# GpSimd instead of TensorE for the sums of one key form

## The chip, the cores and the metric

The kernel runs on one core of a Trainium2 chip. A core has TensorE (PE: matrix products from SBUF into PSUM; PEld is its weight load), VectorE (DVE), ScalarE (ACT), GpSimd (POOL) and SyncE (SP), which issues nearly all DMAs here. Each engine works through its own list of instructions in order and waits on semaphores; an instruction that waits holds up all that stand behind it on the same engine. The metric is the device time of the core in microseconds; smaller is better.

## The reference

One layer of attention over 4096 rows of width 256, with a mask of 4096 x 4096, one global key and one key of the row itself. What matters here is the part below; its products and its softmax over 4096 keys are nearly all of the work.

```python
h = jnp.maximum(_layernorm(x, axis=-1), 0.0)
lQ = masked_x @ Wlq
lK = h @ Wlk
lV = h @ Wlv + blv
local_scores = lQ @ lK.T * scale
local_scores = jnp.where(adj_matrix, local_scores, jnp.float32(-1000000000.0))
max_score = jnp.maximum(jnp.max(local_scores, axis=1, keepdims=True), jnp.maximum(global_scores, es))
le = jnp.exp(local_scores - max_score)
denom = jnp.sum(le, axis=-1, keepdims=True) + ge + ee
res = le / denom @ lV + ge / denom * gV + ee / denom * eV
return x + jnp.maximum(res, masked_x)
```

## The kernel before

**Split numbers.** Every float32 operand of a large product is kept as the sum of two float16 halves (high and low), and a product is made of three float16 products: low by high, high by low, high by high (`product`, lines 1028 to 1031).

**Tiling.** The query rows form 16 pairs of tiles of 128; the keys form four groups of 1024, each of two blocks of 512. A period p is one pair by one group: n = p // 4 is the pair, g = p % 4 the group, and there are 64 periods. A unit u = 2p + t is one tile (t = 0 or 1) of a period: 128 by 1024 scores. Periods 0 to 11 make the scores in the classic way, with eight split products (`classic`). Periods 12 to 63 make them by a scheme of Winograd's kind with seven (`p1` to `p7`), in which sums of the query forms (S1 to S4) meet sums of the key blocks. The key forms are T1, T2 and T4, kept in `hW`, and T3, which is written over the keys of each group's second block: `plain(g, 0, 1, hl)` in `hT`. T3 is the second block's columns of half 1 less those of half 0, each the sum of its high and low parts. T1, T2 and T4 are made on GpSimd in periods up to 9 (`keys_t1`, `keys_t2`, `keys_t4`, by `forms` and `split`), T3 on TensorE, ScalarE and DVE in periods 10 to 12. Only `p7` reads T3.

**The order of the work** is written out by hand, engine by engine, in one loop over p for each. TensorE in period p makes the scores of p, and between their products it multiplies the turned probabilities of units 2p-13 and 2p-12 with the values (`p_times_v`). In the mixed periods the order is p1(p), p7(p-1), p5(p), p6(p), p4(p-1), p2(p), p3(p).

A score bank in PSUM is freed by DVE: the out blocks (`out11`, `out12`, `out21`, `out22`, all on line 1522) add the mask's bias to it, take the row maxima and write the scores to `s32`, a ring of five periods; in mixed periods `add11`, `add12` and `add22` (lines 1553, 1559, 1565) first add a partial product to the bias. out11 uses ps_w, out12 ps_v, the others ps_x. In mixed periods DVE does out12(p-1), add11(p), out22(p-1), add22(p), add12(p), out21(p-1), out11(p), with small work between: q_rows (period % 4 = 1), side_rows (2), mx_scale (3), row_top and row_max (0). `out_block` waits for `s_plo`, that is for the low half of the same tile of five periods ago, before it writes over it in `s32`.

ScalarE in period p makes the bias of the mask (`mask_bias`, line 793), the exponentials of units 2p-10 and 2p-9 (line 806) and their high halves (`p_high`, line 830). GpSimd makes the low halves of the same two units (`p_low`, line 627; for units up to 9 DVE did it). SP then turns high and low halves by DMA (`transpose_p`) for TensorE. Besides, GpSimd makes in period p: `q_sums` and `q_low` where p % 4 is 2, `mx_low` (line 607) where it is 3, `finish` (line 637) where it is 0. `mx_scale` on DVE, `mx_high` on ScalarE and `mx_low` on GpSimd follow each other, and SP's `transpose_mx` turns the result.

Of the kernel before, what the change touches and what calls it, by code (L numbers as in the profile page):

```python
# [24 lines left out]
def build(nc, x, adj, mxT, mx, WlqT, WlkT, Wlv, blv, WgqT, WgkT, Wgv, bgv, Wes, Wev, bev, out):  # L25
# [28 lines left out]
    with ExitStack() as ctx:  # L54
# [135 lines left out]
        eye16 = sb("eye16", [P, 2, P], F16)  # L190

# [30 lines left out]
        s_t3sum, s_t3hi, s_eye = (sem(n) for n in ("s_t3sum", "s_t3hi", "s_eye"))  # L222
# [300 lines left out]
        def _(pool):  # L523
# [70 lines left out]

            def q_sums(n):
                pool.wait_ge(s_qf, 2 * n + 3)
                m = n - PC // NG
                nc.gpsimd.tensor_tensor(f32q[:, S1], f32q[:, A21], f32q[:, A22], ALU.add).then_inc(s_qs, 1)
                nc.gpsimd.tensor_tensor(f32q[:, S3], f32q[:, A11], f32q[:, A21], ALU.subtract).then_inc(s_qs, 1)
                pool.wait_ge(s_qs, 4 * m + 1)  # L600
                nc.gpsimd.tensor_tensor(f32q[:, S2], f32q[:, S1], f32q[:, A11], ALU.subtract).then_inc(s_qs, 1)
                pool.wait_ge(s_qs, 4 * m + 3)
                nc.gpsimd.tensor_tensor(f32q[:, S4], f32q[:, A12], f32q[:, S2], ALU.subtract).then_inc(s_qs, 1)
# [49 lines left out]
            for p in range(4, NPER + LAG_E):  # L653
# [21 lines left out]
                if p in (5, 7, 9):  # L675
                    keys_t4((p - 3) // 2)
            pool.wait_ge(s_xm_end, 32)
# [5 lines left out]
        def _(act):  # L683
# [148 lines left out]
            def keys_t3_high(g):  # L832
                act.wait_ge(s_t3sum, g + 1)
                nc.scalar.activation(plain(g, 0, 1, 0), ps_q[:, g % 2].rearrange("p (j q) -> p j q", q=P), ACT.Copy
                                     ).then_inc(s_t3hi, 1)


# [58 lines left out]
            act.wait_ge(s_const, 4)  # L896
            for k in range(2):
                nc.scalar.activation(eye16[:, k], ident, ACT.Copy, scale=1.0 - 2.0 * k).then_inc(s_eye, 1)
# [12 lines left out]
            for p in range(4, NPER + LAG_E):  # L911
# [23 lines left out]
                if p in (PC - 2, PC):  # L935
                    keys_t3_high(p - PC + 2)
                    keys_t3_high(p - PC + 3)
# [8 lines left out]
        def _(pe):  # L946
# [11 lines left out]
            def project(n, width):  # L958
# [17 lines left out]
                if n == PC // NG + 1:  # L976
                    pe.wait_ge(s_t3, NG)
# [184 lines left out]
            def keys_t3_sum(g):  # L1162

                if g < 2:
                    pe.wait_ge(s_qf, PC - 3)
                else:
                    pe.wait_ge(s_c2, 2)
                for k, (c, hl) in enumerate(((1, 0), (1, 1), (0, 0), (0, 1))):
                    last = nc.tensor.matmul(ps_q[:, g % 2, :], eye16[:, 1 - c], plain(g, c, 1, hl), start=k == 0,
                                            stop=k == 3)  # L1170
                last.then_inc(s_t3sum, 1)

            def es_values(n):
                if n == 0:
                    pe.wait_ge(s_t3, 2)
# [87 lines left out]
            for b in range(1, NB):  # L1263
# [15 lines left out]
                if b == NB - 1:  # L1279
                    pe.wait_ge(s_eye, 2)  # L1280
# [23 lines left out]
            for p in range(4, NPER + LAG_V + 1):  # L1304
                es = p % NG == 3 and 0 <= (p - 11) // NG < NP - 2
                if p < PC:
                    for t in range(2):
                        for b in range(2):
                            if p == PC - 2 and t:
                                keys_t3_sum(b)  # L1310
# [4 lines left out]
                else:  # L1315
# [10 lines left out]
                    if p == PC:  # L1326
                        keys_t3_sum(2)
                        keys_t3_sum(3)
# [31 lines left out]
        def _(dve):  # L1360
# [275 lines left out]
            def keys_t3_low(g):  # L1636
                dve.wait_ge(s_t3hi, g + 1)
                nc.vector.tensor_tensor(plain(g, 0, 1, 1), ps_q[:, g % 2].rearrange("p (j q) -> p j q", q=P),
                                        plain(g, 0, 1, 0), ALU.subtract).then_inc(s_t3, 1)

# [124 lines left out]
            for p in range(4, NPER + LAG_E):  # L1765
# [20 lines left out]
                if p < PC:  # L1786
# [16 lines left out]
                    if p == PC - 2:  # L1803
                        keys_t3_low(0)
                        keys_t3_low(1)
# [20 lines left out]
                else:  # L1826
# [20 lines left out]
                    if p == PC:  # L1847
                        keys_t3_low(2)
                        keys_t3_low(3)
# [85 lines left out]
```

## Time and profile before

| | |
|---|---|
| median of 3 runs | 729.83 us (729.60 to 729.88) |
| the profiled execution's own time | 729.67 us |
| its span, first to last instruction | 727.8 us |
| TensorE busy | 721.6 us, 99% |
| VectorE (DVE) busy | 566.9 us, 78% |
| ScalarE (ACT) busy | 532.3 us, 73% |
| GpSimd (POOL) busy | 433.2 us, 60% |
| TensorE's granted clock, mean | 1.000 |

A row of a timeline gives the start in microseconds from the span's start, the length, the engine, the line of the kernel, the operation, the tensors (out<-in), the shapes and how many instructions were merged into the row; in brackets stands the idle time of the engine before it and what ended that. Matrix products overlap, so the distance from one start to the next tells what one costs TensorE, not its length. A row of a line gives the count, the shortest, middle and longest duration in ns, and the first and last start.

### The profile page before, as it was taken

The numbers are of one execution on the slowest core, as the hardware profiler recorded it, in microseconds if no ns is written. First come the engines' busy times: TensorE is split into PE (matmuls) and PEld (weight loads), VectorE is DVE, ScalarE is ACT, GpSimd is POOL, SyncE is SP. The second block draws the span as 40 slices with busy tenths as digits, with TensorE's granted clock in tenths as the row PEclk, the third lists the DMA queues.
The fourth block names the chain that finished last, engine by engine and source line by source line (L and its number), as shares of the span: only waits on it lengthen the run. The fifth ranks groups of instructions, "written<-read, shape, count | busy, mean of one in ns | idle before, by whom it ended". The sixth has DMA issues, their size and how long they took to land.

```text
span 727.8 us, 15215 instructions
## 1 busy us (share of the span) xinstructions
PE 721.6 (99%) x5344; PEld 513.1 (70%) x5344; DVE 566.9 (78%) x1349; ACT 532.3 (73%) x709; POOL 433.2 (60%) x300
## 2 busy tenths in 40 slices
PE   8999999999999999999999999999999999999998
PEld 7677566667766777676767676676777776676798
DVE  6975988777887797878887887878878787876545
ACT  6885967858677777776878687678767777777690
POOL 4779889455465455556545655565556545644584
PEclk9999999999999999999999999999999999999999
DMA  9783777869779888988878797989888798888797
GB/s 301 133 179 76 161 154 150 158 136 215 159 158 177 171 157 150 205 156 173 171 166 159 153 205 138 193 159 180 172 168 163 148 209 148 176 172 178 137 183 152
DMA packets 364764, 121.93 MB, mean 168 GB/s; under 512 B 324752, under 2 KB 364688, under 8 KB 364688
## 3 DMA queue, kind: packets, MB, share of 16 engines
q1 hardware_dynamic: 364144, 120.44, 81.8%
q8 instruction: 42, 0.69, 0.4%
q10 hardware_dynamic: 544, 0.52, 0.2%
q14 instruction: 34, 0.28, 0.1%
HBM read 36.57 MB, written 4.19 MB: 56 GB/s over the span
## 4 chain that ended last, share of the span: by engine, by line
PE 87%; POOL 3%; issue 3%; DVE 3%; ACT 2%; DMA 1%; DVEq 0%; SPq 0%; POOLq 0%; ACTq 0%
PE ps_u L1153 13%; PE ps_u L1157 13%; PE ps_u L1155 13%; PE ps_x L1031 7%; PE ps_x L1029 7%; PE ps_x L1030 7%; PE ps_q L953 4%; PE ps_v L1029 3%; PE ps_v L1031 3%; PE ps_v L1030 3%; POOL p_base L627 2%; PE ps_w L1029 2%; PE ps_w L1030 2%; PE ps_w L1031 2%; PE ps_q L1219 1%
## 5 line engine op out<-in xcount | busy, mean ns | idle before, releaser
L627 POOL TENSOR_TENSOR p_base<-s,p_base 128x1024 f16<-128x1024 f32 x112 | 242.3, 2164 | 229.1 <-ACT p_base L830 224.4
L1155 PE MATMUL ps_u<-v_rows,pT_base 128*128 128x256 f16 x944 | 257.3, 273 | 0.0
L1157 PE MATMUL ps_u<-v_rows,pT_base 128*128 128x256 f16 x944 | 257.3, 273 | 0.0
L1153 PE MATMUL ps_u<-v_rows,pT_base 128*128 128x256 f16 x944 | 257.3, 273 | 0.0
L793 ACT ACTIVATE bias<-adj,big 128x1024 f32<-128x1024 uint8 x127 | 156.5, 1236 | 130.8 <-DVE bmax L1522 128.9
L806 ACT ACTIVATE s<-s,negm,invc 128x1024 f32<-128x1024 f32 x128 | 157.0, 1226 | 8.8 <-DVE negm L1578 8.8
L830 ACT ACTIVATE p_base<-s 128x1024 f16<-128x1024 f32 x122 | 129.0, 1057 | 4.8 <-DMA pT_base<-p_base 0.9
L1153 PEld LDWEIGHTS ps_u<-v_rows,pT_base 128*128 128x128 f16 x944 | 92.3, 98 | 52.0
L1155 PEld LDWEIGHTS ps_u<-v_rows,pT_base 128*128 128x128 f16 x944 | 92.4, 98 | 51.9
L1522 DVE CUSTOM_DVE_ANT_0 s<-ps_x,bias 128x512 f32<-128x512 f32 x128 | 87.3, 686 | 47.1 <-PE ps_x L1031 43.0
L1157 PEld LDWEIGHTS ps_u<-v_rows,pT_base 128*128 128x128 f16 x944 | 92.4, 98 | 10.7
L1031 PE MATMUL ps_x<-hT,qT 128*128 128x512 f16 x152 | 57.6, 379 | 0.0
L1030 PE MATMUL ps_x<-hT,qT 128*128 128x512 f16 x152 | 57.6, 379 | 0.0
L1029 PE MATMUL ps_x<-hT,qT 128*128 128x512 f16 x152 | 57.6, 379 | 0.0
L1565 DVE TENSOR_TENSOR bias<-ps_v,bias 128x512 f32<-128x512 f32 x52 | 36.0, 692 | 25.9 <-PE ps_v L1031 22.7
L1522 DVE CUSTOM_DVE_ANT_0 s<-ps_w,bias 128x512 f32<-128x512 f32 x64 | 43.8, 684 | 10.1 <-PE ps_w L1031 5.2
L1553 DVE TENSOR_TENSOR bias<-ps_x,bias 128x512 f32<-128x512 f32 x52 | 35.8, 689 | 18.1 <-PE ps_x L1031 17.8
L1522 DVE CUSTOM_DVE_ANT_0 s<-ps_v,bias 128x512 f32<-128x512 f32 x64 | 44.0, 688 | 2.5 <-PE ps_v L1031 0.9
L1621 DVE SCALAR_TENSOR_TENSOR r_base<-bev_b,w,r_base 128x256 f32<-128x256 f32 x30 | 39.5, 1317 | 1.1
L1029 PE MATMUL ps_x<-hW,qT 128*128 128x512 f16 x104 | 39.4, 379 | 0.0
L1030 PE MATMUL ps_x<-hW,qT 128*128 128x512 f16 x104 | 39.4, 379 | 0.0
L1031 PE MATMUL ps_x<-hW,qT 128*128 128x512 f16 x104 | 39.4, 379 | 0.0
(255 smaller groups left out, 1315.4 us busy)
## 6 DMA issues: line engine op xcount, KB each, us to landing
adj<-adj SPq DMA_DIRECT2D x64, 256.0 KB, 3.2
pT_base<-p_base SPq DMA_TRANSPOSE x234, 3.2
s<-x SPq DMA_DIRECT2D x7, 512.0 KB, 7.9
f32q<-mx SPq DMA_DIRECT2D x14, 256.0 KB, 3.6
xm<-x SPq DMA_DIRECT2D x14, 256.0 KB, 3.0
xm<-mx SPq DMA_DIRECT2D x14, 256.0 KB, 3.6
out<-t_sb SPq DMA_DIRECT2D x14, 256.0 KB, 2.6
mxT_f<-mxT SPq DMA_DIRECT2D x4, 256.0 KB, 3.1
```

The lines of the kernel that those rows point to most:

```text
L627: nc.gpsimd.tensor_tensor(p_rows(u)[:, 1], s32[:, p % NS, u % 2], p_rows(u)[:, 0], ALU.subtract).then_inc(s_plo, 1)
L793: nc.scalar.activation(bias[:, u % NBI].rearrange("p b k -> p (b k)"), adj8[:, p % 2, t], ACT.Identity, bias=big[:, n % 2, 1, t:t + 1], sc ...
L806: nc.scalar.activation(s32[:, p % NS, t], s32[:, p % NS, t], ACT.Exp, bias=negm[:, n % 2, t:t + 1], scale=invc[:, n % 4, t:t + 1], accum_o ...
L830: nc.scalar.activation(p_rows(u)[:, 0], s32[:, p % NS, t], ACT.Copy).then_inc(s_phi, 1)
L1029: nc.tensor.matmul(bank, q_form(n, f, 1), keys(0), start=start, stop=False, skip_group_check=True)
L1030: nc.tensor.matmul(bank, q_form(n, f, 0), keys(1), start=False, stop=False, skip_group_check=True)
L1031: return nc.tensor.matmul(bank, q_form(n, f, 0), keys(0), start=False, stop=stop, skip_group_check=True)
L1153: nc.tensor.matmul(acc, turn[:, 0, j], v_rows[:, kc, 0:D], start=opens, stop=False, skip_group_check=True)
L1155: nc.tensor.matmul(acc, turn[:, 0, j], v_rows[:, kc, D:2 * D], start=False, stop=False, skip_group_check=True)
L1157: done = nc.tensor.matmul(acc, turn[:, 1, j], v_rows[:, kc, 0:D], start=False, stop=end, skip_group_check=True)
L1522: nc.vector.tensor_tensor_reduce(out=s32[:, p % NS, t, b * BLOCK:(b + 1) * BLOCK], in0=bank, in1=bias[:, u % NBI, b], scale=1.0, scalar=-3 ...
L1621: nc.vector.scalar_tensor_tensor(r12[:, t], bev_b[:, :], w3[:, t, 1:2], r12[:, t], ALU.mult, ALU.add).then_inc(s_r, 1)
```

## The change

TensorE's products of T3's four groups with the identity and its negative go (`keys_t3_sum`, 16 products of 128 x 512), with them ScalarE's `keys_t3_high`, DVE's `keys_t3_low`, the float16 identity `eye16` and its three semaphores. GpSimd gets `keys_t3`: three sums, a cast and a subtraction for a group, group 0 at the end of its period 10, group 1 in 11, group 2 in 12 and group 3 in 14. It waits until the classic products have read the group for the last time (`s_p7`). Waits of `es_values(0)` and `project(4)` on `s_t3`, which kept the PSUM bank ps_q free for T3, go. `p7` and SP's `transpose_mx(5)` wait for `s_t3` as before.

```diff
+            def keys_t3(g):
+
+                pool.wait_ge(s_p7, PC - NG + g + 1)
+                pool.wait_ge(*((s_t3, g) if g else (s_t4, NG)))
+                forms(twv[:, 0], plain(g, 1, 1, 0), plain(g, 1, 1, 1), ALU.add)
+                forms(twv[:, 0], twv[:, 0], plain(g, 0, 1, 0), ALU.subtract)
+                forms(twv[:, 0], twv[:, 0], plain(g, 0, 1, 1), ALU.subtract)
+                split(twv[:, 0], plain(g, 0, 1, 0), plain(g, 0, 1, 1), s_t3)
...
                 if p in (5, 7, 9):
                     keys_t4((p - 3) // 2)
+                if p in (PC - 2, PC - 1, PC, PC + 2):
+                    keys_t3(min(p - PC + 2, NG - 1))
...
-            def keys_t3_high(g):
-                act.wait_ge(s_t3sum, g + 1)
-                nc.scalar.activation(plain(g, 0, 1, 0), ps_q[:, g % 2].rearrange("p (j q) -> p j q", q=P), ACT.Copy
-                                     ).then_inc(s_t3hi, 1)
...
-            act.wait_ge(s_const, 4)
-            for k in range(2):
-                nc.scalar.activation(eye16[:, k], ident, ACT.Copy, scale=1.0 - 2.0 * k).then_inc(s_eye, 1)
...
-                if p in (PC - 2, PC):
-                    keys_t3_high(p - PC + 2)
-                    keys_t3_high(p - PC + 3)
...
-                if n == PC // NG + 1:
-                    pe.wait_ge(s_t3, NG)
...
-            def keys_t3_sum(g):
-
-                if g < 2:
-                    pe.wait_ge(s_qf, PC - 3)
-                else:
-                    pe.wait_ge(s_c2, 2)
-                for k, (c, hl) in enumerate(((1, 0), (1, 1), (0, 0), (0, 1))):
-                    last = nc.tensor.matmul(ps_q[:, g % 2, :], eye16[:, 1 - c], plain(g, c, 1, hl), start=k == 0,
-                                            stop=k == 3)
-                last.then_inc(s_t3sum, 1)
-
             def es_values(n):
-                if n == 0:
-                    pe.wait_ge(s_t3, 2)
...
-                    pe.wait_ge(s_eye, 2)
...
-                            if p == PC - 2 and t:
-                                keys_t3_sum(b)
...
-                    if p == PC:
-                        keys_t3_sum(2)
-                        keys_t3_sum(3)
...
-            def keys_t3_low(g):
-                dve.wait_ge(s_t3hi, g + 1)
-                nc.vector.tensor_tensor(plain(g, 0, 1, 1), ps_q[:, g % 2].rearrange("p (j q) -> p j q", q=P),
-                                        plain(g, 0, 1, 0), ALU.subtract).then_inc(s_t3, 1)
...
-                    if p == PC - 2:
-                        keys_t3_low(0)
-                        keys_t3_low(1)
...
-                    if p == PC:
-                        keys_t3_low(2)
-                        keys_t3_low(3)
```

## Rows read from the trace of the kernel before

**Rows 1.** The page, part 1: busy time, share of the span and instructions.
```profile
PE 721.6 (99%) x5344; PEld 513.1 (70%) x5344; DVE 566.9 (78%) x1349; ACT 532.3 (73%) x709; POOL 433.2 (60%) x300
```

**Rows 2.** Timeline of TensorE, 123 to 220 us: start, length, instruction, idle before.
```profile
123.77 1.03 PE L1169 MATMUL ps_q<-hT,eye 128*128 128x512 f16 x4
124.63 0.38 PE L1029 MATMUL ps_x<-hT,qT 128*128 128x512 f16 x1
...
142.86 0.38 PE L1029 MATMUL ps_x<-hT,qT 128*128 128x512 f16 x1
...
146.12 1.89 PE L1169 MATMUL ps_q<-hT,eye 128*128 128x512 f16 x8
...
166.77 0.38 PE L1029 MATMUL ps_v<-hW,qT 128*128 128x512 f16 x1
...
176.55 0.38 PE L1029 MATMUL ps_v<-hW,qT 128*128 128x512 f16 x1
...
219.82 0.39 PE L1029 MATMUL ps_v<-hW,qT 128*128 128x512 f16 x1 [0.91 <-DVE bmax L1522]
```

**Rows 3.** Timeline of DVE, 130 to 176 us.
```profile
130.62 0.69 DVE L1522 CUSTOM_DVE_ANT_0 s<-ps_x,bias 128x512 f32<-128x512 f32 x1 [2.62 <-POOL p_base L627]
...
136.80 0.68 DVE L1522 CUSTOM_DVE_ANT_0 s<-ps_w,bias 128x512 f32<-128x512 f32 x1
...
140.02 0.69 DVE L1522 CUSTOM_DVE_ANT_0 s<-ps_x,bias 128x512 f32<-128x512 f32 x1
...
163.06 0.68 DVE L1522 CUSTOM_DVE_ANT_0 s<-ps_w,bias 128x512 f32<-128x512 f32 x1
...
164.75 0.69 DVE L1522 CUSTOM_DVE_ANT_0 s<-ps_v,bias 128x512 f32<-128x512 f32 x1
...
175.63 0.68 DVE L1522 CUSTOM_DVE_ANT_0 s<-ps_v,bias 128x512 f32<-128x512 f32 x1
```

**Rows 4.** Timeline of GpSimd (POOL), 128 to 181 us.
```profile
128.33 2.12 POOL L627 TENSOR_TENSOR p_base<-s,p_base 128x1024 f16<-128x1024 f32 x1
133.55 2.14 POOL L627 TENSOR_TENSOR p_base<-s,p_base 128x1024 f16<-128x1024 f32 x1 [3.09 <-ACT p_base L830]
...
140.78 1.16 POOL L607 TENSOR_TENSOR q_hl<-f32q,q_hl 128x512 f16<-128x512 f32 x1 [1.91 <-ACT q_hl L763]
145.36 2.14 POOL L627 TENSOR_TENSOR p_base<-s,p_base 128x1024 f16<-128x1024 f32 x1 [3.42 <-ACT p_base L830]
...
150.00 1.27 POOL L637 TENSOR_TENSOR t_sb<-t_sb,xm 128x512 f32<-128x512 f32 x1
157.03 2.13 POOL L627 TENSOR_TENSOR p_base<-s,p_base 128x1024 f16<-128x1024 f32 x1 [5.76 <-ACT p_base L830]
...
173.12 2.31 POOL L627 TENSOR_TENSOR p_base<-s,p_base 128x1024 f16<-128x1024 f32 x1
180.04 2.13 POOL L627 TENSOR_TENSOR p_base<-s,p_base 128x1024 f16<-128x1024 f32 x1 [4.62 <-ACT p_base L830]
```

**Rows 5.** Lines 834 and 1638: min, median, max ns, first and last start.
```profile
L834 ACT ACTIVATE hT<-ps_q x4: 578/588/598, 127.7 to 148.0; 128x512 f16<-128x512 f32 x4
...
L1638 DVE TENSOR_TENSOR hT<-ps_q,hT x4: 680/681/687, 131.9 to 150.2; 128x512 f16<-128x512 f32 x4
```

**Rows 6.** Timeline of GpSimd, 49 to 55 us: first and last of six.
```profile
49.10 1.16 POOL L563 TENSOR_TENSOR tw<-hT 128x512 f32<-128x512 f16 x1
...
54.61 1.16 POOL L563 TENSOR_TENSOR tw<-hT 128x512 f32<-128x512 f16 x1
```

**Rows 7.** Three lines of DVE: min, median, max ns, first and last start.
```profile
L1621 DVE SCALAR_TENSOR_TENSOR r_base<-bev_b,w,r_base x30: 484/485/2397, 133.6 to 694.8; 128x256 f32<-128x256 f32 x30
...
L1450 DVE TENSOR_SCALAR invc<-rpow x16: 153/216/1565, 19.3 to 624.1; 128x2 f32<-128x2 f32 x16
...
L1553 DVE TENSOR_TENSOR bias<-ps_x,bias x52: 678/691/693, 144.6 to 676.5; 128x512 f32<-128x512 f32 x52
```

**Rows 8.** The waits of all engines: in total, times, longest.
```profile
DVE s L1522 <- POOL p_base L627: 6.5, 4, 2.6
```

More of the change, by code:

```diff
@@ L188, in build @@
         cqs = sb("cqs", [P, 2])
-        eye16 = sb("eye16", [P, 2, P], F16)
         s_x = [sem(f"s_x{i}") for i in range(XG + 2)]
@@ L221, in build @@
         s_t1, s_t2, s_t4, s_t3, s_tw = (sem(n) for n in ("s_t1", "s_t2", "s_t4", "s_t3", "s_tw"))
-        s_t3sum, s_t3hi, s_eye = (sem(n) for n in ("s_t3sum", "s_t3hi", "s_eye"))
         s_bias = sem("s_bias")
```

## The prediction

> **What bounds the kernel now.** I read the page's first part, then TensorE's timeline around the places that the change touches, then the waits. TensorE is busy for 99% of the span [rows 1], and behind its prologue it stands still at one place, 0.91 us before the product p5 of period 19 (the row at 219.82, [rows 2]). So microseconds taken from TensorE count in full as long as the other engines keep up with it. They keep up only just: p5(p) needs the bank ps_v, which DVE frees with out12(p-1). out12(14) ends 0.69 us after its start at 175.63 [rows 3], at 176.31, and p5(15) starts at 176.55 [rows 2]: 0.2 us of slack. At p5(14) it is 166.77 against 165.44 [rows 2, 3], 1.3 us; at the first mixed product p1(12), which needs out22(11), it is 142.86 against 140.71 [rows 2, 3], 2.1 us.
>
> The other link to look at is s32, the ring of five score buffers. DVE may write period p's first half only when the low half of unit 2p-10 has been split off (p_low, L627, on GpSimd from period 10 on), and the second half only after unit 2p-9. That wait is there already: out21(10) starts at 130.62 after 2.62 us of waiting [rows 3], 0.17 us behind the end of p_low(11) [rows 4]. So GpSimd's lateness reaches TensorE by p_low, then DVE's out blocks, then a PSUM bank.
>
> **What the change removes.** Sixteen identity products: four take 123.77 to 124.63, 0.86 us, and four times that is 3.45 us, half in period 10 and half in period 12 [rows 2]. TensorE waits nowhere else there, so with all covers in place the profiled time of 729.67 falls by 3.45. Four ScalarE copies (median 0.59 us) and four DVE subtractions (0.68 us) go too, 2.4 and 2.7 us [rows 5]. Neither engine sets the end there, so they are worth nothing by themselves; they let DVE start what follows in period 10 at 131.9, 1.2 us sooner. The waits of es_values(0) and project(4) on these keys go, and the two copies of the identity in the prologue: no TensorE idle row shows either, so nothing.
>
> **What it adds.** A group is three sums, a cast and a subtraction on GpSimd, of the shapes that keys_t1 runs. keys_t1(0) runs from 49.10 to the start of the next form at 54.61, 5.5 us for five instructions [rows 6]; four groups are 22 us. GpSimd is in order, so behind each group stand the two p_low of the next period. The idle time ahead of them is 3.09 us (unit 12), 3.42 (unit 14), 5.76 (unit 16) and 4.62 (unit 20) [rows 4]: 5.5 us fits in one of the four. The new wait on s_p7 is for the classic products of periods 8 to 11, two or three periods back, and stops nothing. The keys come in time: the groups are written in periods 10, 11, 12 and 14 and read by p7 in periods 13 to 16, two or three periods of 9.8 us (p5(14) to p5(15), [rows 2]) later. On SP transpose_mx(5), with unit 22's transposes and the next loads queued behind it, waits for s_t3 some three periods later than before, but also for mx_low(5), which stands behind group 3 on GpSimd: the new time of s_t3 is never the last, and SP pays nothing by itself.
>
> GpSimd and DVE also block each other. L1621 takes 0.48 us alone and up to 2.40 us, L1450 0.15 us and up to 1.57; L1553, with one operand in PSUM, is never stretched (0.68 to 0.69 us) [rows 7]. The out blocks and adds are of the latter kind; side_rows, row_top, q_rows, row_max and weights are of the former. [...]
>
> For the sums below I take such a DVE instruction to delay GpSimd by 0.15 us (the p_low at 173.12 took 2.31 instead of 2.13 us beside one [rows 4]) and to end 0.3 us after GpSimd's instruction; the lower bound is that neither ever stretches the other.
>
> The walk, each step from the row of before:
>
> 1. p_low(11) ends at 130.45. Group 0 follows to 135.9, or 136.5 with the four side_rows instructions between. p_low(12) ends at 138.1 to 138.8 instead of 135.69. out11(11) starts 0.17 behind, at 138.2 to 138.9 instead of 136.80, and the stretch from there to the end of out22(11), 3.91 us in before [rows 3], ends at 142.1 to 142.8. TensorE could start p1(12) at 142.86 - 1.72 = 141.14 and gets its bank at 142.2 to 142.9: 1.0 to 1.7 us of the first 1.72 are lost.
> 2. mx_scale(4) stands behind out12(11) on DVE, mx_high(4) behind that on ScalarE and mx_low(4) behind that on GpSimd: 140.78 becomes 142.2 to 142.9. From there GpSimd doesn't rest: mx_low 1.15, group 1 5.5 (6.0 with row_top between), units 14 and 15 4.3, finish(0) 1.3, group 2 5.5 (5.9 with q_rows), units 16 and 17 4.3. p_low(14) ends at 151.0 to 152.2 instead of 147.50, p_low(16) at 162.0 to 163.6 instead of 159.16, p_low(17) at 164.2 to 165.8 (durations of [rows 4, 6]).
> 3. out11(13) needs p_low(16): 162.2 to 163.8 instead of 163.06. The row scales behind it on DVE are of the kind that is blocked and now meet p_low(17); in before they and the weights took the 1.0 us from the end of out11(13) at 163.74 to out12(13) at 164.75 [rows 3], unblocked. They now begin 0.3 us behind the end of p_low(17), at 166.1, or, if nothing blocks, at the end of out11(13), 162.9; with the 1.0 us and the block of 0.69, out12(13) ends at 164.6 to 167.6 instead of 165.44. p5(14) starts at 164.7 to 167.7 against 166.77 before.
> 4. From out12(13) a tight chain leads to out12(14): mask_bias(29), exp and high half of unit 18, its p_low, q_low, p_low(19), side_rows, in 10.2 us (165.44 to 175.63, [rows 3]). It shifts as a whole, by -0.8 to 2.1 us, and p5(15), with 0.2 us of slack, by -1.0 to 1.9 us.
> 5. Group 3 starts behind p_low(19), at 175.42 plus the shift, and makes p_low(20) and p_low(21) later by a further 0.9 and 0.7 us (5.5 us into 4.62, [rows 4]). No out block is due for them yet; mx_scale(5) on DVE may be blocked 0.7 us longer. 0 to 0.7 us.
>
> After period 15 GpSimd has its old load again and some 4 us of rest in a period, but TensorE has no rest to make up with, so what it is behind at p5(15) or p5(16) stays. The 1 us at 219.82 ends the same chain and moves with it. I take +1.9 at p5(15), the end with the blocking, since rows show that blocking wherever GpSimd works back to back, and a little for step 5: +2.0. The ends are -1.0 and, with row_max(2) in step 2 blocked once by a GpSimd instruction of 1.1 us, +1.9 + 0.7 + 1.1 = +3.7.
>
> **The rivals.** *The groups fit* (faster, the other side). The price is 3.45 us less, 726.2; less the 0.9 us of step 5, 727.1. It holds if p_low(16) ends before DVE is ready for out11(13), that is before 163.06 - 3.45 = 159.6. For it: GpSimd rests 40% of the span [rows 1], 5.76 us ahead of unit 16, and DVE and ScalarE are relieved. Against it: in step 2 GpSimd has no rest between 143 and 164. It would need mx_low(4) on time and group 2 hidden in full.
>
> *Lost and won cancel* (no change). GpSimd is late, but DVE and GpSimd slip past each other between the short instructions, so that the lower ends of the steps hold: -1.0, or 728.7 profiled and 728.8 as a median; with half of the blocking, 730.3. For it: group 0's own idle time is short of only 2.4 us, and the upper ends need a block at nearly every meeting. Against it: L1621 and L1450 show blocks of 1.4 and 1.9 us [rows 7].
>
> *It does something else*: group 3 is late for its own product. p7(15) reads it in period 16, two periods later; group 3 ends at some 175.42 + 2.1 + 5.5 = 183 us, and p7(15) stands a period behind p5(15), 176.55 + 9.8 = 186 or later. It would have to be some 3 us later still: under 0.02, inside the slower case.
>
> **How the numbers follow.** Profiled 729.67 plus 2.0 is 731.67; the median of the runs is 0.16 above the profiled execution, so 731.8. A measurement can tell about 0.2%, 1.46 us, from no change. The forecast, slower by more, with its own range of 731.3 to 734.2: 0.5. Cancelled, within: 0.32. The groups fit, faster by more: 0.18. The faster case reaches from 726.2 to 728.4, some half of it below 727.0; the slower one ends at 729.8 + 3.7 = 733.5, and mishaps of its kind that I have not walked may add as much as 0.7 again. So the range is 727.0 to 734.2, which leaves out about 0.09 below and 0.08 above.
>
> **What would show it.** In the profile after, group 0 ends at 135.9 to 136.7 and p_low(12) at 138 to 139; a wait of DVE's out blocks for p_low far above the 6.5 us of before [rows 8]; TensorE idle of 1 to 2 us before p1(12) and again around p5(13) to p5(15), which before had none; rows of L1450 and L1621 above 1 us in periods 10 to 14. If TensorE shows no idle time between 130 and 180 us, the walk is wrong and the gain stays. If p_low(12) is late but p1(12) isn't, step 1 is at fault; if p_low(16) is on time, step 2.

## The result, and the profile after

The changed kernel takes 731.60 us (median of 9 runs, 731.35 to 731.77) against 729.73 for the kernel before beside it (729.47 to 729.95): a ratio of 1.0024, with an interval of 1.0016 to 1.0033. The profiled execution took 731.64 us, 1.97 more than that of before. The forecast was 731.8.

All rows have the form of those in front of the prediction. The line numbers have moved: out blocks L1497, p_low L633, p_high L838, the forms' sums L560, cast L565 and subtraction L568, side_rows L1593 and L1596, row_max L1547 to L1553, q_rows L1396 to L1420, row scales from L1425 on, mx_scale from L1471 on, mixed and classic products L1023.

The page's first part, against [rows 1]: TensorE's busy time has fallen by 2.1 us, GpSimd's has risen by 21.5.

```profile
PE 719.5 (99%) x5328; PEld 511.7 (70%) x5328; DVE 568.6 (78%) x1345; ACT 529.9 (73%) x703; POOL 454.7 (62%) x320
```

All rows of TensorE's timeline behind its prologue that show idle time; before had one, the last of these [rows 2].

```profile
142.89 0.38 PE L1023 MATMUL ps_x<-hT,qT 128*128 128x512 f16 x1 [1.47 <-DVE bmax L1497]
...
157.12 0.39 PE L1023 MATMUL ps_v<-hW,qT 128*128 128x512 f16 x1 [1.64 <-DVE bmax L1497]
...
164.67 0.39 PE L1023 MATMUL ps_x<-hT,qT 128*128 128x512 f16 x1 [0.21 <-DVE bmax L1497]
...
178.17 0.39 PE L1023 MATMUL ps_v<-hW,qT 128*128 128x512 f16 x1 [0.92 <-DVE bmax L1497]
...
190.44 0.39 PE L1023 MATMUL ps_v<-hW,qT 128*128 128x512 f16 x1 [0.59 <-DVE bmax L1497]
...
222.14 0.39 PE L1023 MATMUL ps_v<-hW,qT 128*128 128x512 f16 x1 [0.88 <-DVE bmax L1497]
```

These are p1(12), p5(13), p1(14), p5(15), p5(16) and p5(19); each waits for a bank that an out block frees. A stall costs 0.16 to 0.17 us more than its brackets say, since a product's start-to-start distance is what counts. From start to start they are 1.64, 1.81, 0.38, 1.08, 0.76 and 1.04, in sum 6.71 us; before had 1.08 at p5(19) and two of 0.13 later on that are gone, in sum 1.34. So the sum of the case is -3.45 (the identity products) + 6.71 - 1.34 = +1.92, with 0.13 by which this execution's prologue was longer +2.05; p1(62) starts 2.05 us later than in before.

Who made DVE late, in the list of waits; the first of them was 6.5 in before [rows 8].

```profile
DVE s L1497 <- POOL p_base L633: 13.4, 6, 4.2
...
PE ps_v L1023 <- DVE bmax L1497: 4.0, 4, 1.6
```

GpSimd around groups 0, 1 and 2 (the rows named tw and hT are the groups):

```profile
128.60 2.13 POOL L633 TENSOR_TENSOR p_base<-s,p_base 128x1024 f16<-128x1024 f32 x1
130.69 1.16 POOL L560 TENSOR_TENSOR tw<-hT 128x512 f32<-128x512 f16 x1
...
136.38 4.40 POOL L633 TENSOR_TENSOR p_base<-s,p_base 128x1024 f16<-128x1024 f32 x2
142.86 1.16 POOL L613 TENSOR_TENSOR q_hl<-f32q,q_hl 128x512 f16<-128x512 f32 x1 [2.08 <-ACT q_hl L771]
143.98 1.16 POOL L560 TENSOR_TENSOR tw<-hT 128x512 f32<-128x512 f16 x1
...
149.88 4.22 POOL L633 TENSOR_TENSOR p_base<-s,p_base 128x1024 f16<-128x1024 f32 x2
...
160.79 2.13 POOL L633 TENSOR_TENSOR p_base<-s,p_base 128x1024 f16<-128x1024 f32 x1
```

Where p_low stood with a rest of 3.09, 3.42 and 5.76 us ahead of it [rows 4], it now stands right behind a group, and between 142.86 and 162.92 GpSimd doesn't rest. The last of them, p_low(16), was held by two things at once. It stands behind group 2, but its high half on ScalarE came just as late: ScalarE waited for out12(12), with which DVE was late, made the mask's bias and then the exponentials and the high half of unit 16:

```profile
157.16 1.24 ACT L801 ACTIVATE bias<-adj,big 128x1024 f32<-128x1024 uint8 x1 [6.34 <-DVE bmax L1497]
...
159.65 1.06 ACT L838 ACTIVATE p_base<-s 128x1024 f16<-128x1024 f32 x1
```

That high half ends at 160.71, and p_low(16) starts 0.08 us later, at 160.79 (in before 0.07 us later). So lateness is handed on in two ways: by GpSimd's own list, and from DVE's out blocks through ScalarE back to p_low.

DVE, in three stretches: side_rows beside group 0 and the out block that follows; row_max(2) beside finish(0) and group 2; q_rows beside p_low(16).

```profile
132.13 1.23 DVE L1593 SCALAR_TENSOR_TENSOR r_base<-gv_b,w,blv_b 128x256 f32<-128x256 f32 x1
133.40 1.26 DVE L1596 SCALAR_TENSOR_TENSOR r_base<-bev_b,w,r_base 128x256 f32<-128x256 f32 x1
...
138.87 0.69 DVE L1497 CUSTOM_DVE_ANT_0 s<-ps_w,bias 128x512 f32<-128x512 f32 x1 [2.16 <-POOL p_base L633]
...
152.19 0.69 DVE L1497 CUSTOM_DVE_ANT_0 s<-ps_w,bias 128x512 f32<-128x512 f32 x1 [4.17 <-POOL p_base L633]
...
153.00 1.12 DVE L1549 TENSOR_TENSOR mrow<-mloc,invc 128x2 f32<-128x2 f32 x1
154.15 1.19 DVE L1551 TENSOR_TENSOR mtop<-mrow,ges 128x2 f32<-128x2 f32 x1
155.38 1.08 DVE L1553 TENSOR_SCALAR negm<-mtop 128x2 f32<-128x2 f32 x1
156.37 0.68 DVE L1497 CUSTOM_DVE_ANT_0 s<-ps_v,bias 128x512 f32<-128x512 f32 x1
...
159.82 1.02 DVE L1408 TENSOR_TENSOR rtrue<-rmax,mu 128x2 f32<-128x2 f32 x1
160.87 2.07 DVE L1412 TENSOR_SCALAR rclamp<-rtrue 128x2 f32<-128x2 f32 x1
...
164.53 0.69 DVE L1497 CUSTOM_DVE_ANT_0 s<-ps_w,bias 128x512 f32<-128x512 f32 x1
...
166.54 0.69 DVE L1497 CUSTOM_DVE_ANT_0 s<-ps_v,bias 128x512 f32<-128x512 f32 x1
```

The rows of 128x2 are instructions of 0.16 to 0.17 us where GpSimd rests. Here each of them lasts until the GpSimd instruction beside it ends: L1412 to 162.94, p_low(16) to 162.92.

### The profile page after: what moved, and what is told of

It reads as the page before. It is cut to its first block, busy times and chain, and to the rows that moved or that the text cites. A ratio compares the mean times of both kernels' runs of the same rounds, so it can differ in the third digit from the quotient of the medians.

```text
span 729.9 us, 15194 instructions
## 1 busy us (share of the span) xinstructions
PE 719.5 (99%) x5328; PEld 511.7 (70%) x5328; DVE 568.6 (78%) x1345; ACT 529.9 (73%) x703; POOL 454.7 (62%) x320
## 4 chain that ended last, share of the span: by engine, by line
PE 69%; POOL 8%; issue 4%; DVE 2%; ACT 1%; DVEq 0%; POOLq 0%; ACTq 0%
PE ps_u L1147 12%; PE ps_u L1151 12%; PE ps_u L1149 12%; PE ps_x L1025 5%; PE ps_x L1024 5%; PE ps_x L1023 5%; PE ps_q L949 4%; POOL p_base L633 4%; PE ps_v L1023 3%; PE ps_v L1025 3%; PE ps_v L1024 3%; POOL tw L560 2%; PE ps_w L1025 1%; PE ps_w L1024 1%; PE ps_w L1023 1%
## 5 line engine op out<-in xcount | busy, mean ns | idle before, releaser
L633 POOL TENSOR_TENSOR p_base<-s,p_base 128x1024 f16<-128x1024 f32 x112 | 242.0, 2163 | 210.3 <-ACT p_base L838 200.9
L838 ACT ACTIVATE p_base<-s 128x1024 f16<-128x1024 f32 x122 | 129.0, 1057 | 5.5 <-DMA pT_base<-p_base 1.7
L1497 DVE CUSTOM_DVE_ANT_0 s<-ps_x,bias 128x512 f32<-128x512 f32 x128 | 87.2, 686 | 47.0 <-PE ps_x L1025 43.5
L1023 PE MATMUL ps_x<-hT,qT 128*128 128x512 f16 x152 | 57.6, 379 | 1.7 <-DVE bmax L1497 1.7
L1497 DVE CUSTOM_DVE_ANT_0 s<-ps_w,bias 128x512 f32<-128x512 f32 x64 | 43.8, 685 | 15.7 <-POOL p_base L633 10.7
L1497 DVE CUSTOM_DVE_ANT_0 s<-ps_v,bias 128x512 f32<-128x512 f32 x64 | 44.0, 688 | 2.7 <-PE ps_v L1025 0.6
L1596 DVE SCALAR_TENSOR_TENSOR r_base<-bev_b,w,r_base 128x256 f32<-128x256 f32 x30 | 41.0, 1366 | 1.1
L1023 PE MATMUL ps_x<-hW,qT 128*128 128x512 f16 x104 | 39.4, 379 | 0.0
```

The source lines that it names most:

```text
L633: nc.gpsimd.tensor_tensor(p_rows(u)[:, 1], s32[:, p % NS, u % 2], p_rows(u)[:, 0], ALU.subtract).then_inc(s_plo, 1)
L838: nc.scalar.activation(p_rows(u)[:, 0], s32[:, p % NS, t], ACT.Copy).then_inc(s_phi, 1)
L1023: nc.tensor.matmul(bank, q_form(n, f, 1), keys(0), start=start, stop=False, skip_group_check=True)
L1497: nc.vector.tensor_tensor_reduce(out=s32[:, p % NS, t, b * BLOCK:(b + 1) * BLOCK], in0=bank, in1=bias[:, u % NBI, b], scale=1.0, scalar=-3 ...
L1596: nc.vector.scalar_tensor_tensor(r12[:, t], bev_b[:, :], w3[:, t, 1:2], r12[:, t], ALU.mult, ALU.add).then_inc(s_r, 1)
```

## The experiments

**The theory** is that of the prediction: TensorE wins its 3.45 us, and GpSimd, late by a group, takes more than that back through p_low, DVE's out blocks and the banks; DVE's instructions that GpSimd blocks add to it. **Its rivals**: the cost lies in GpSimd's time alone and not in the blocking; the lost TensorE time has to do with the way T3 is read by p7; any move of T3 to GpSimd loses, wherever the groups stand.

Ratios below are to the kernel before in the same comparison (medians 729.50 to 729.61). "Stalls" are TensorE's, from start to start, in the profiled execution; before has 1.34.

### What the work on TensorE was worth

keys_t3 and its waits are taken away: T3 is left out altogether, and p7 multiplies with the plain second block.

```diff
-                if p in (PC - 2, PC - 1, PC, PC + 2):
-                    keys_t3(min(p - PC + 2, NG - 1))
...
-                if n == PC // NG:
-                    pe.wait_ge(s_t3, g + 1)
```

> T3 is left out: no engine makes it, and p7 multiplies with the second block's keys as they are. All else is as in the changed kernel, so this is what the change would give if GpSimd's part were free. Theory (GpSimd is late and hands its lateness to TensorE through p_low, s32, DVE's out blocks and the PSUM banks): the idle times of TensorE before p1(12) (1.64 us after the change), p5(13) (1.81), p1(14), p5(15) (1.08) and p5(16) (0.76) are gone, and the whole of 3.45 us is won: 726.3, within 725.8 to 727.0. Rival (the chain on DVE, ScalarE and GpSimd between periods 13 and 19 has its own pace, and TensorE can't get ahead of it whatever is done with T3): the idle time before p5(15) to p5(19) grows by up to what was won, 727.5 to 729.8.

Measured: 725.38 us, ratio 0.9942 (0.9928 to 0.9956), stalls 1.00, at p5(19) alone. This is 0.4 below the expected range. The gain to be had is 4.1 us: 3.45 of identity products, 0.34 of the stalls of before, and 0.2 in the prologue of the profiled execution. So the changed kernel paid 1.87 + 4.14 = 6.0 us for its four groups.

### Both ways at once

T3 stays on TensorE as in before; besides, GpSimd runs the same five instructions for each group, at the places of the change, on the first block's keys and into a tile that nothing reads.

```diff
+                if p in (PC - 2, PC - 1, PC, PC + 2):
+                    keys_t3_again(min(p - PC + 2, NG - 1))
```

> The kernel before, and on top of it GpSimd's five instructions for each group at the places of the change (on the first block's keys, into a tile that nobody reads); TensorE, ScalarE and DVE make T3 as before. So this is GpSimd's load alone. Theory: GpSimd's lateness sets the time of periods 12 to 16, and TensorE's 3.45 us of identity products lie in time that it would wait anyway: about as long as the changed kernel or up to 1.5 us longer (DVE and ScalarE have their T3 work too), 731.5 to 733.2. Rival (loss and gain simply add: 729.8 plus the 5.4 us of idle time that the change brought): 735.2.

Measured: 731.59 us, ratio 1.0029 (1.0019 to 1.0039), stalls 3.36. With all 16 identity products back on TensorE it takes as long as the changed kernel, not the 735.2 of the rival that adds the two: stalls fall from 6.71 to 3.36, by what TensorE works more. In this stretch GpSimd sets the time, and TensorE's 3.45 us are free. The loss comes from GpSimd's 22 us, not from who reads T3 or from a wait that moved.

### The price, group by group

First group 0 alone in its place, then groups 0 and 1; the others are left out.

```diff
-                if p in (PC - 2, PC - 1, PC, PC + 2):
-                    keys_t3(min(p - PC + 2, NG - 1))
+                if p == PC - 2:
+                    keys_t3(0)
```

> Group 0 alone is made on GpSimd, in period 10 as in the changed kernel; groups 1, 2 and 3 of T3 are left out altogether. It isolates the first step of the walk. Theory (each period's idle time of GpSimd absorbs what it can): a stall of 1.6 to 2.0 us before p1(12), as with groups 0 and 1 (1.95), and then none before p5(13) to p5(16), since GpSimd's rests ahead of units 14 and 16 (3.42 and 5.76 us in before) take the lateness up. Time: 725.38 (no T3 at all) plus 1.8 = 727.0 to 727.6. Rival (lateness, once there, is carried on by the blocking whatever follows): stalls before p5(13) or p5(14) again, and 728.5 or more.

> From the changed kernel, groups 0 and 1 alone are made on GpSimd (periods 10 and 11), groups 2 and 3 are left out (p7 multiplies with those keys as they are). With T3 left out altogether it was 725.4. Theory (lateness is handed on group by group): TensorE's idle time before p1(12) (1.64 us) stays, since only group 0 causes it; that before p5(13) (1.81) stays too, since group 1 makes p_low(14) 4.5 us late and the row maximum behind it is blocked; those before p5(14) to p5(16) go, since units 16 to 21 are on time again: 725.4 + 1.6 + 1.8 = 728.8, within 728.2 to 729.4. Rival (the last two groups do the damage, the first stalls being made up for later): 726 to 727.5.

Measured: group 0 alone 727.97 us, ratio 0.9979 (0.9970 to 0.9988); groups 0 and 1 730.12, ratio 1.0008 (0.9999 to 1.0017). The row of TensorE with group 0 alone:

```profile
142.61 0.38 PE L1023 MATMUL ps_x<-hT,qT 128*128 128x512 f16 x1 [1.77 <-DVE bmax L1497]
```

From start to start 1.94 at p1(12), then nothing before 0.34 at p5(15): GpSimd's rests do take up one group's lateness, and step 1 is shown by itself. The time was 0.4 above what was expected of it. With groups 0 and 1 the expectation (728.8) was missed by 1.3: 1.95 at p1(12), 1.03 at p5(13), and then 0.69 at p5(14) and 1.09 at p5(15), though groups 2 and 3 weren't there. That isn't for want of a rest on GpSimd, which stood still for 4.70 us ahead of p_low(16):

```profile
159.82 2.13 POOL L633 TENSOR_TENSOR p_base<-s,p_base 128x1024 f16<-128x1024 f32 x1 [4.70 <-ACT p_base L838]
```

Group 1 had made p_low(14) and with it out12(12) late, ScalarE waited 5.57 us for out12(12), and so unit 16 came late from ScalarE, 2.3 us later than with group 0 alone. Behind out11(13) the row scales then met p_low(17) (L1425 took 1.92 us).

Each against the kernel before beside it, the medians go from -4.14 (no T3) to -1.53 (group 0), +0.62 (groups 0 and 1) and +1.87 (all four), in steps of 2.6, 2.2 and 1.3 us. That is the order in which they were added; in another order the shares would differ.

### Busy, but not reading

T3 is left out, and each group is replaced by memsets of the same tile: 9 of them (5.18 us), then 10 (5.77).

```diff
-                forms(twv[:, 0], plain(g, 1, 1, 0), plain(g, 1, 1, 1), ALU.add)
...
+                for i in range(FILL):
+                    pool.wait_ge(s_tw, step[0])
+                    nc.gpsimd.memset(tw[:, 0], 0.0).then_inc(s_t3 if i == FILL - 1 else s_tw, 1)
+                    step[0] += i < FILL - 1
```

> As the changed kernel, but each group's five instructions on GpSimd are replaced by nine memsets of the scratch tile, chained by the same semaphore: about as long, with no operand read; T3 is left out. Theory (lateness by time on GpSimd is the larger part, blocking between DVE and GpSimd the rest): TensorE's idle time before p1(12) shrinks from 1.64 to about 1.0 us, the row maximum of pair 2 (1.1 us three times after the change) takes its 0.2 us three times, and the total is 728.5 to 730.8. Rival a (blocking costs nothing): 731.4 to 731.8, as the changed kernel, if the nine last 5.5 us. Rival b (blocking is all): 726.3 to 727.3. Their length is read from the trace first; if it is far from 5.5 us the run says only what that length costs.

> As the run with nine memsets a group (5.18 us a group, 728.9), with ten: 5.76 us, so that the real 5.5 us lie between the two. T3 is left out. Theory: the time lost goes with GpSimd's occupied time, some 0.3 to 0.8 us more for 0.58 us a group, 729.2 to 729.8; what then lies between the middle of the two runs (about 729.2) and the changed kernel's 731.6 is the price of the blocking, some 2.4 us. Rival (the difference of nine memsets to the real group was only their shorter length): 731 or more.

Measured: 728.87 us with 9 (ratio 0.9990, 0.9982 to 0.9999), 730.87 with 10 (ratio 1.0020, 1.0011 to 1.0029); the second missed its 729.2 to 729.8. GpSimd and DVE in period 10, with 9 memsets:

```profile
130.45 5.18 POOL L599 MEMSET tw<- 128x512 f32 x9
```

```profile
132.43 0.48 DVE L1597 SCALAR_TENSOR_TENSOR r_base<-bev_b,w,r_base 128x256 f32<-128x256 f32 x1
...
137.89 0.69 DVE L1498 CUSTOM_DVE_ANT_0 s<-ps_w,bias 128x512 f32<-128x512 f32 x1 [4.06 <-POOL p_base L634]
```

side_rows takes its 0.48 us: memsets don't block it, while group 0 stretched it to 1.26. Yet p_low is late and DVE waits 4.06 us for it, and p1(12) stalls 1.05, as expected. So most of the 6.0 us come from GpSimd's occupancy, and the slope is steep: 0.59 us more in each group cost 2.0 us. The fillers don't free DVE of all blocking, though. row_max(2), which was to take 0.2 us three times, took 1.12 and 1.19 us beside p_low(15) and finish(0), which lateness had moved there, and its third instruction, with one SBUF input, ended with a memset (153.50 to 154.03):

```profile
153.62 0.43 DVE L1554 TENSOR_SCALAR negm<-mtop 128x2 f32<-128x2 f32 x1
```

A group of the changed kernel takes 5.5 us unstretched [rows 6] and 5.7 as it stands (group 0, 130.69 to 136.38). Between the two fillers in a straight line, 5.5 us would be at +0.4 against before and 5.7 at +1.1; the changed kernel is at +1.9. By that estimate the blocking by the groups' own instructions is 0.7 to 1.4 of the 6.0; no run takes out the blocking by GpSimd's other work.

### In pieces, in the rests

All four groups on GpSimd, but cut up: two sums of group 0 ahead of p_low(12), the third ahead of p_low(13), the cast and the last subtraction behind it, and the like for the others, so that no p_low stands behind a whole group.

```diff
                 if live:
                     p_low(u)
+                if p == 11:
+                    keys_t3(0, 2, 3)
...
                 if live:
                     p_low(u + 1)
+                if p == 11:
+                    keys_t3(0, 3, 5)
```

> All four groups on GpSimd as in the changed kernel, with the same instructions, but laid in pieces into the idle times of GpSimd: group 0 two sums behind unit 11, one behind unit 12, cast and subtraction behind unit 13; group 1 three sums behind mx_low(4), the rest behind finish(0); group 2 right behind it; group 3 three sums behind unit 17, the rest behind q_sums(4). Theory (it is lateness of p_low, not the work as such): p_low(12) is late by at most 0.3 us instead of 3.0, p_low(14) by under 1 instead of 4.5, p_low(16) by about 2; TensorE's idle time before p1(12) and p5(13) falls from 3.4 to under 1 us, 726.5 to 728.5. Rival (the load of 22 us in periods 10 to 15 is too much wherever it stands): 730 to 731.6.

Measured: 732.34 us, ratio 1.0040 (1.0027 to 1.0053): the slowest of all, and a plain miss. p_low(12) on GpSimd, then DVE:

```profile
132.74 2.31 POOL L637 TENSOR_TENSOR p_base<-s,p_base 128x1024 f16<-128x1024 f32 x1
```

```profile
131.82 1.23 DVE L1611 SCALAR_TENSOR_TENSOR r_base<-gv_b,w,blv_b 128x256 f32<-128x256 f32 x1
133.09 2.23 DVE L1614 SCALAR_TENSOR_TENSOR r_base<-bev_b,w,r_base 128x256 f32<-128x256 f32 x1
135.25 1.38 DVE L1611 SCALAR_TENSOR_TENSOR r_base<-gv_b,w,blv_b 128x256 f32<-128x256 f32 x1
136.66 2.23 DVE L1614 SCALAR_TENSOR_TENSOR r_base<-bev_b,w,r_base 128x256 f32<-128x256 f32 x1
138.81 0.68 DVE L1515 CUSTOM_DVE_ANT_0 s<-ps_w,bias 128x512 f32<-128x512 f32 x1
```

p_low(12) ends at 135.05, sooner than in before, as intended. But now side_rows meets p_low with no rest between, and its four instructions take 7.07 us, where they take 1.9 unblocked and took 3.8 in before. out11(11) starts at 138.81, which is where p_low's lateness had put it in the changed kernel (138.87), and this time it waits for nothing but its place on DVE. The same delay came by the other way: lateness and blocking aren't added here, the later of the two counts. From start to start p1(12) stalled 2.19 us. In period 13 out11(13) waited 2.28 us for p_low(16), the row scales behind it were blocked, p5(14) stalled 3.08 us, and TensorE's clock fell (last section).

### Fewer groups, in the longest rests

Groups 0 and 1 are made on TensorE as before, 2 and 3 on GpSimd in periods 12 and 14; then the same with group 3 in period 13; then group 3 alone on GpSimd, in period 12. All compute the whole result.

```diff
+                if p == 12:
+                    keys_t3(2)
+                if p == 14:
+                    keys_t3(3)
...
-                    if p == PC:
-                        keys_t3_sum(2)
-                        keys_t3_sum(3)
```

> Groups 0 and 1 as before (TensorE, ScalarE and DVE in period 10), groups 2 and 3 as in the change (GpSimd, periods 12 and 14); TensorE has 1.72 us less than before. Theory: GpSimd is free until period 12, group 2 fits into the 5.8 us that it rested before unit 16, and only group 3 makes units 20 and 21 late by about 1 us: 728.3 to 729.6, no idle time before p1(12) and p5(13). Rival (any group on GpSimd costs as much as its share of the change): 729.7 minus 1.72 plus half of 5.4 us = 730.7.

> As the kernel with groups 0 and 1 on TensorE and groups 2 and 3 on GpSimd in periods 12 and 14 (728.2), but group 3 in period 13, behind unit 17, where GpSimd rests 3.5 us before the query sums and 2.0 us before unit 18. Theory: the 0.48 us of idle time before p5(16) goes, q_sums(4) comes about 2 us later but no later than ScalarE asks for it: 727.6 to 728.0. Rival (q_sums(4) delays the high half of the query forms, and with it the whole chain of period 14): 728.5 to 729.5.

> Only group 3 goes to GpSimd, in period 12, the period with the longest rest (5.76 us ahead of unit 16); groups 0, 1 and 2 stay on TensorE, ScalarE and DVE as before. Four identity products, 0.86 us, are saved. Theory (a group that fits into one rest costs nothing): p_low(16) on time within 0.6 us, no new stall, 729.5 - 0.86 = 728.4 to 728.9. Rival (a GpSimd group costs TensorE 1.3 us or more wherever it stands, by blocking): 729.5 or more, with a stall before p5(13) or p5(14).

Measured: 728.20 us (ratio 0.9981, 0.9973 to 0.9990), 729.28 (0.9997, 0.9988 to 1.0006), 727.96 (0.9981, 0.9972 to 0.9990). The first and the third beat both kernels, and came 0.1 and 0.4 us below their expected ranges; the second missed its range and met its rival's time. In the third TensorE is spared 0.86 us and its one stall falls from 1.08 to 0.31 in the profiled execution, the fastest of its 11: a group that stands in the longest rest (5.76 us) costs TensorE no stall, and the rival that any move loses is refuted. What went wrong in the second, with group 3 in period 13, GpSimd's timeline shows, and then TensorE's:

```profile
161.53 1.15 POOL L563 TENSOR_TENSOR tw<-hT 128x512 f32<-128x512 f16 x1
...
169.17 2.13 POOL L637 TENSOR_TENSOR p_base<-s,p_base 128x1024 f16<-128x1024 f32 x1
```

```profile
176.36 0.39 PE L1041 MATMUL ps_v<-hW,qT 128*128 128x512 f16 x1 [1.45 <-DVE bmax L1531]
```

GpSimd is busy without a rest up to p_low(18), which starts at 169.17 just as in before, though TensorE runs 1.8 us ahead; the chain from there takes 1.6 of the 1.8 us back at p5(15).

### Group 3 cut in two

Of the version with periods 12 and 14 a stall of 0.48 before p5(16) was left. Group 3's last subtraction is moved behind p_low(21), once behind mx_low(5), once ahead of it (shown).

```diff
                 if live:
                     p_low(u + 1)
+                if p == 15:
+                    keys_t3(3, first=False)
                 if p % NG == 3 and QH <= (p + 5) // NG < NP:
                     mx_low((p + 5) // NG)
```

> As the version with groups 2 and 3 on GpSimd in periods 12 and 14 (728.2), but the last subtraction of group 3 stands behind p_low(21) in period 15 and not ahead of p_low(20). It asks whether the 0.48 us stall before p5(16) comes from group 3 being longer (5.5 us) than the rest that it stands in (4.62). Theory: p_low(20) and p_low(21) come 0.7 to 1.2 us sooner, the stall before p5(16) shrinks below 0.2, the stall before p5(19) takes part of what is won: 727.7 to 728.2. Rival: the stall comes from mx_scale(5) blocked on DVE beside GpSimd's work, which is as long as before: the stall stays within 0.15 us and the time is 728.1 to 728.5; and if more meetings with GpSimd cost more than lateness does, as in the version with all four groups in pieces, over 728.5.

> As the version with group 3 in two pieces, with the last subtraction moved by one place on GpSimd: behind p_low(21) and ahead of mx_low(5), not behind it. In the last run p7(15) waited 1.81 us for that subtraction, which stood behind mx_low(5) (GpSimd rested 1.91 us ahead of it, 182.5 to 184.44). Theory: the subtraction runs from 182.7 to 183.9, p7(15) at 184.9 waits for nothing, the stall before p5(16) is below 0.2 too, and p1(17) comes 1.8 to 1.9 us sooner than in before; the stall before p5(19) stays at 1.0 or shrinks: 727.4 to 728.0. Rival: the subtraction, now beside mx_scale(5) on DVE, delays that chain (mx_scale, mx_high, mx_low, out12) by 0.5 us or more, and p5(16) stalls by 0.3 or more as in the version with group 3 in one piece: 728.0 to 728.6.

Measured: 729.41 us behind mx_low (ratio 0.9995, 0.9986 to 1.0004), 729.01 ahead of it (0.9988, 0.9979 to 0.9997). Both miss, for two reasons. Behind mx_low, the keys are late for their own product (this profiled execution, of 728.31 us, is the fastest of its 11):

```profile
186.86 0.38 PE L1049 MATMUL ps_x<-hT,qT 128*128 128x512 f16 x1 [1.81 <-POOL hT L609]
```

That is p7(15), the rival "does something else" of the prediction, which the changed kernel itself doesn't show (its group 3 ends at 182.9). I had overlooked the wait of mx_low(5) for ScalarE, which held the subtraction up. Ahead of mx_low this wait is gone, but p5(16) stalls 0.85 us, more than the 0.48 that the move was to take away: the rival on record. In period 14, where the two kernels don't differ, the profiled execution met another block as well (last section).

The traces do show where the 0.48 us came from. p5(16) needs the bank that out12(15) frees, and mx_scale(5) stands ahead of out12(15) on DVE. First DVE, then GpSimd's p_low(20) and p_low(21) of the version in periods 12 and 14, then DVE of the version ahead of mx_low:

```profile
181.59 1.82 DVE L1507 TENSOR_SCALAR mcl<-mmax 128x2 f32<-128x2 f32 x1
```

```profile
179.18 4.21 POOL L637 TENSOR_TENSOR p_base<-s,p_base 128x1024 f16<-128x1024 f32 x2
```

```profile
183.80 1.08 DVE L1517 TENSOR_SCALAR mscale<-mcl 128x2 int32<-128x2 int32 x1
```

mx_scale(5) is held until p_low(21) ends (183.41 and 183.39), in before too, but there only for 1.12 us. From the out block ahead of mx_scale(5) to out12(15) it is 5.02 us in before and 5.73 here, and with the subtraction behind mx_low 4.94 (mx_scale(5) 1.03): that move did what it was meant for at p5(16), and lost it at p7(15). Ahead of mx_low it is 6.10: mx_scale(5) is held by p_low(21) for 1.28 us and then by the subtraction, 183.70 to 184.85, for 1.08.

## Why the prediction was right, point by point

Size and sign were right: +2.0 expected, +1.97 measured between the profiled executions. That they agree to 0.03 us is in part luck, since errors of -0.3, +0.7 and -0.3 us in the later steps cancel. By its steps:

1. **Right, each number in its range.** Group 0 ended at 136.4, p_low(12) at 138.7, out22(11) at 142.75, p1(12) started at 142.89 and lost 1.64 us. Group 0 alone showed the stall in the same place (1.94).
2. **Right for GpSimd, wrong for TensorE.** p_low(14), p_low(16) and p_low(17) ended at 152.0, 162.9 and 165.6, all in range. But the walk let TensorE pass period 13 unharmed, with row_max(2) as an extra for the upper end. Its three blocked instructions took 3.39 us, 2.9 more than their 0.16 each, out12(12) ended 3.76 us later than in before, and p5(13) stalled 1.81. With that, 3.45 us were lost by 157 us: the whole gain, a period sooner than in the walk. Groups 0 and 1 together, without group 2, showed a part of it (1.03). The walk brought p_low(16) late by GpSimd's list alone, where ScalarE held its high half back as long.
3. **Wrong in its mechanism, near in its number.** out11(13) didn't wait for p_low(16), and the row scales weren't held until p_low(17) ended. q_rows had been blocked up to the end of p_low(16) at 162.92, so out11(13) came at 164.53, and the row scales and the weights then took 1.3 us (1.0 in before). out12(13) ended at 167.23, inside 164.6 to 167.6; p5(14) came at 167.30. The sign that was to show it, rows of L1450 (now L1425) above 1 us in periods 10 to 14, isn't there: the longest took 0.48. The block that the step names did occur with groups 0 and 1 alone and with the pieces (L1425 and L1443, 1.92 and 1.32 us).
4. **Right.** The chain from out12(13) to out12(14) shifted as a whole, by 1.80 at both ends; p5(15) was 1.62 late, where +1.9 was taken.
5. **Too small.** mx_scale(5) on DVE was held until p_low(21), which group 3 had made late, ended at 187.09:

```profile
185.02 2.10 DVE L1473 TENSOR_SCALAR mcl<-mmax 128x2 f32<-128x2 f32 x1
```

In before this took 1.12, also up to the end of p_low(21). p5(16) stalled 0.76 us and was 2.39 late, against "0 to 0.7" and a little in the sum. At p5(19) and behind it 0.34 came back, since the last stalls are smaller than those of before, or gone, and so the total met the forecast: 0.3 too much up to step 4, 0.7 too little in step 5, and 0.3 that came back, which the walk didn't have.

**Which instructions are blocked.** It isn't only those with two SBUF inputs. L1412, L1473 and L1553 of the changed kernel are TENSOR_SCALAR, with one input, and took 2.07, 2.10 and 1.08 us; so was L1450 in [rows 7], the prediction's own example. The Trainium skill, SBUF — State Buffer, "Who interferes with whom", names tensor_scalar among the operations that can take the pair of SBUF ports shared with GpSimd, in their 2-port modes; the rows agree with the page, though no row here tells in which mode an instruction ran. The Trainium skill also says there that GpSimd instructions that only write don't contend with a two-input DVE instruction: the memset rows agree (0.48 us). In the run with 9 memsets, beside them only TENSOR_SCALAR was stretched (0.43 to 0.47 us for 0.17).

**The rivals.** "The groups fit" held for one group in period 12 and for two in 12 and 14, but not for four; its deciding point, p_low(16) before 159.6, was missed by 3.3 us. "Lost and won cancel" needed the lower ends of the steps; p_low(14), p_low(16) and p_low(17) came in the upper halves of their ranges, and side_rows, row_max(2) and q_rows were all blocked. Groups 0 and 1 alone (1.0008) and group 3 in period 13 (0.9997) came out level, but with stalls of more than 1 us, not because DVE and GpSimd slipped past each other.

## What to carry to other kernels

An engine that rests 40% of the span can have no room in the stretch where the work must go: hold the new piece against the rest ahead of the next due instruction, period by period, and move only those pieces that fit (here one or two groups of four, 0.2% faster, where four were 0.2% slower). Work put into GpSimd's rests also costs DVE the unblocked time that its short SBUF instructions had there; in the one cutting that was tried here, smaller pieces made more such meetings, not fewer. And a rest that a profile of before shows is no promise: what comes next may itself come late by another engine.

## What the runs showed of the hardware that was not expected

**TensorE's clock fell behind a single long stall.** Of the profiled executions that of the version in pieces is the only one in which the granted clock left 1.00 behind the prologue. TensorE, then its windows (length; PE, PEld, DVE, ACT and POOL busy with counts; granted clock; DMA share; GB/s):

```profile
168.09 0.39 PE L1041 MATMUL ps_v<-hW,qT 128*128 128x512 f16 x1 [2.91 <-DVE bmax L1515]
```

```profile
164.00:166.00 2.00, 1.18 (x9) 0.61 (x7) 2.00 (x3) 0.00 (x0) 2.00 (x2) 1.00 1.15 131
...
168.00:170.00 2.00, 1.91 (x9) 1.22 (x10) 1.77 (x6) 1.87 (x2) 1.92 (x5) 0.68 1.21 266
170.00:172.00 2.00, 2.00 (x9) 0.94 (x7) 1.34 (x3) 1.97 (x4) 1.92 (x3) 0.50 0.53 145
172.00:174.00 2.00, 2.00 (x16) 1.49 (x15) 1.14 (x2) 1.97 (x4) 2.00 (x2) 0.97 0.13 26
```

It had been busy since 142.8 and stood still for 2.9 us. Behind the stall three products ran at the old pace (0.22 to 0.24 us from start to start), then, from 168.8 until about 172 us, all took twice as long (0.43 for one of the same size), at half the clock (1.2 of 2.4 GHz). p5(14) was 1.32 us later than in before and p1(15) 3.00: 1.7 us for the clock. After the stalls of up to 2.0 us, from start to start, in the other profiled executions, and of 2.19 at p1(12) in this one, the clock stayed at 1.00. That the stall is the cause rests on one trace. Four of the five executions of this version have a mean clock of 0.998; the fifth, with 1.000, took 732.58 us, no less than the others, so the 1.7 us can't be taken off the whole time. Three of the 11 executions with group 0 alone have a mean of 0.999, and no trace.

**A few hundredths of a microsecond decide who blocks whom.** The two versions with group 3 cut in two have the same instructions up to period 15. In period 14 side_rows and p_low(18) start at nearly the same time; DVE and GpSimd of the one, then DVE and GpSimd of the other:

```profile
166.88 0.48 DVE L1638 SCALAR_TENSOR_TENSOR r_base<-bev_b,w,r_base 128x256 f32<-128x256 f32 x1
```

```profile
166.95 2.40 POOL L643 TENSOR_TENSOR p_base<-s,p_base 128x1024 f16<-128x1024 f32 x1 [2.13 <-ACT p_base L852]
```

```profile
167.11 2.44 DVE L1638 SCALAR_TENSOR_TENSOR r_base<-bev_b,w,r_base 128x256 f32<-128x256 f32 x1
```

```profile
167.14 2.13 POOL L643 TENSOR_TENSOR p_base<-s,p_base 128x1024 f16<-128x1024 f32 x1 [2.14 <-ACT p_base L852]
```

In the first GpSimd took longer (2.40 us for 2.13), in the second DVE did (2.44 for 0.48), and out12(14) came 1.21 us later. The runs of each lie in two groups, 728.3 to 728.9 and 729.4 to 729.8, and 728.1 to 728.3 and 729.0 to 729.3: that this meeting separates them is likely, but only one execution of each has a trace.

**The prologue differs from one execution to the next.** At 60 us, ahead of every change but the two copies of the identity, TensorE of the profiled executions stood -0.50 to +0.44 us from that of before; shifts of a few tenths between two traces can't be told from it without a sum that starts behind the prologue.
